# FFN weight loads two at a time behind x, block 0's projection moved to the last quarter of the last pair, and warm-up matmuls

### What is the reference?

```python
# hidden_states: (8, 4096, 1024) f32; 16 heads of 64; FFN width 4096
x = layernorm(x + attn(x))     # no scale or shift
x = layernorm(x + ffn(x))

def attn(x):
    q, k, v = split(x @ c_attn_kernel.T + c_attn_bias, 3)
    scores = einsum("bqhd,bkhd->bhqk", q / sqrt(64), k) + causal_bias
    return (softmax(scores) @ v) @ c_proj_kernel.T + c_proj_bias

def ffn(x):
    return gelu(x @ w1 + b1) @ w2 + b2      # exact gelu
```

### Which lines change?

The loads of x for blocks 0 and 1 and the bias add of block 0 are put ahead of w1 at g = 0 of the last pair. A w1 load waits for the one two before it, and each w2 load, in both halves, for the third-last weight load of the list. The attention rows of block 0 are loaded at g = 3. Its projection is put between the units from g = 6 at 0.9 credits per unit (from g = 4 at 0.45 before), with an empty step of 10 credits ahead of its transposes. The load of bqk waits for the first piece of x, and 30 matmuls of zeros with 512 columns stand at the head of the PE queue.

```diff
-    ld_bqk = sp.dma(slot("bqk"), bqk, bqk_d)
+    ld_bqk = sp.dma(slot("bqk"), bqk, bqk_d, first_x[0])
...
+    t_warm = dve.put(lambda: v.memset(sq[0], 0.0))
+
+    def warm():
+        for _ in range(30):
+            r = t.matmul(bank(6), ones, sq[0], start=True, stop=True)
+        return r
+    pe.put(warm, t_warm, t_ones)
...
         for f in range(8):
             ld_w1.append(pool.dma(
                 slot(f"w1_{f}"), w1[:, FF * f : FF * f + FF], w1_d[128 * f : 128 * f + 128, :],
-                wqk_done[NPAIR - 1], wv_done[3]))
+                wqk_done[NPAIR - 1], wv_done[3], ld_w1[f - 2] if f > 1 else None))
...
     def load_w2(lo, hi, *after):
...
-                w2_d[256 * c : 256 * c + 256, :].rearrange("(k p) c -> p k c", p=128), *after))
+                w2_d[256 * c : 256 * c + 256, :].rearrange("(k p) c -> p k c", p=128),
+                (ld_w1 + ld_w2)[-3], *after))
...
             if p == NPAIR - 1 and g == 0:
+                load_x(0)
+                load_x(1)
+                add_bias(0)
                 load_w1()
             if p == NPAIR - 1 and g == 1:
                 load_w2(0, 8, q2_done[NPAIR - 2])
-            if p == NPAIR - 1 and g == 4:
-                load_block(0)
-                load_x(1)
-                add_bias(0)
-                fill.extend(proj_steps(0, True) + turn_steps(0, True))
-                rate[0] = 0.45
+            if p == NPAIR - 1 and g == 3:
+                load_at(0)
+            if p == NPAIR - 1 and g == 6:
+                fill.extend(proj_steps(0, True) + [(10.0, lambda: None)] + turn_steps(0, True))
+                rate[0] = 0.9
```

### What did one profiled run look like?

One profiled execution on the slowest core, in us unless ns is written; L12 is line 12 of the kernel. 1 busy time (PEld: TensorE's weight loads), 2 busy tenths in 40 slices (PEclk: granted clock), 3 DMA queues, 4 the chain that ended last, 5 costly groups with the idle time before them and its releaser, 6 DMA issues.

```text
span 2405.9 us, 47060 instructions; the slowest of 8 cores (2392.9 to 2405.9 us)
## 1 busy us (share of the span) xinstructions
PE 2176.6 (90%) x20096; PEld 1324.6 (55%) x20096; DVE 772.4 (32%) x1924; ACT 1366.9 (57%) x1666; POOL 218.0 (9%) x181
## 2 busy tenths in 40 slices
PE   5997998999989999899828899999999999999997
PEld 3553654545546455455414466666666666666665
DVE  3434334333333443343202133222333222322221
ACT  1894888989999989999929522222222222222222
POOL 2000000000000000000100211111111111111110
PEclk9999999999999999999969899999999999999999
DMA  9500100001000000000690320111111111111000
GB/s 145 85 15 3 30 6 15 10 8 28 6 14 13 6 19 8 6 13 6 105 180 6 72 66 28 34 44 45 44 44 45 45 44 45 45 44 44 19 1 35
DMA packets 52553, 88.57 MB, mean 37 GB/s; under 512 B 3200, under 2 KB 35968, under 8 KB 51328
## 3 DMA queue, kind: packets, MB, share of 16 engines
q0 software_dynamic: 16784, 33.56, 9.0%
q1 hardware_dynamic: 35568, 52.00, 6.5%
HBM read 93.94 MB, written 25.17 MB: 50 GB/s over the span
## 4 chain that ended last, share of the span: by engine, by line
PE 79%; ACT 8%; DVE 8%; issue 2%; another core or an unknown queue 2%; DMA 1%; POOL 0%; POOLq 0%; DVEq 0%; ACTq 0%
PE ps L784 18%; PE ps L766 18%; PE ps L263 11%; PE ps L427 11%; PE ps L474 8%; ACT work L443 8%; PE ps L356 5%; PE ps L617 4%; DVE qkv L274 4%; DVE work L801 2%; PE ps L293 1%; DMA xT<-xb 1%; DVE stat L297 1%; PE ps L507 1%
## 5 line engine op out<-in xcount | busy, mean ns | idle before, releaser
L443 ACT ACTIVATE work<-ps,cb 128x1024 bf16<-128x1024 f32 (+3 forms) x1152 | 1122.0, 1053 | 205.9 <-PE ps L427 199.4
L774 ACT ACTIVATE work<-ps,b_s 128x256 bf16<-128x256 f32 x512 | 242.4, 474 | 785.8 <-PE ps L766 785.8
L784 PE MATMUL ps<-qkv,work 128*128 128x512 bf16 x2048 | 525.6, 379 | 21.3 <-DVE work L801 20.9
L766 PE MATMUL ps<-work,xT 128*128 128x256 bf16 x4096 | 532.3, 273 | 1.5 <-DVE work L511 1.5
L766 PEld LDWEIGHTS ps<-work,xT 128*128 128x128 bf16 x4096 | 401.4, 98 | 157.7 <-issue 1.8
L474 PEld LDWEIGHTS ps<-qkv,work 128*128 128x128 bf16 x8448 | 395.6, 98 | 159.8 <-issue 36.9
L427 PE MATMUL ps<-qkv 64*128 64x512 bf16 (+3 forms) x2304 | 433.6, 371 | 40.5 <-ACT work L443 36.0
L474 PE MATMUL ps<-qkv,work 128*128 128x65 bf16 x8448 | 441.9, 195 | 4.1 <-DVE work L493 2.3
L263 PE MATMUL ps<-xT,work 128*128 128x512 bf16 x1024 | 341.6, 387 | 67.9 <-DVE qkv L274 50.3
L784 PEld LDWEIGHTS ps<-qkv,work 128*128 128x128 bf16 x2048 | 198.0, 98 | 208.5 <-issue 29.0
L263 PEld LDWEIGHTS ps<-xT,work 128*128 128x128 bf16 x1024 | 79.6, 97 | 225.9 <-issue 213.2
(11 more groups left out here) (39 smaller groups left out, 730.7 us busy)
## 6 DMA issues: line engine op xcount, KB each, us to landing
work<-x SPq DMA_DIRECT2D x16, 1024.0 KB, 5.2
out<-work SPq DMA_DIRECT2D x16, 1024.0 KB, 4.0
attn_s<-work SPq DMA_DIRECT2D x64, 128.0 KB, 1.7
xT<-w POOLq DMA_DIRECT2D x8, 1024.0 KB, 33.3
qkv<-w POOLq DMA_DIRECT2D x16, 512.0 KB, 41.7
work<-attn_s SPq DMA_DIRECT2D x16, 512.0 KB, 6.3
xT<-xb POOLq DMA_DIRECT2D x7, 1024.0 KB, 45.5
work<-wqk POOLq DMA_DIRECT2D x7, 512.0 KB, 6.1
```

The lines of the kernel that those rows point to most:

```text
L443: lambda: sc.activation(pb, ps, AF.Exp, bias=cb[:, 8 * p + g : 8 * p + g + 1], scale=0.125),
L766: r = t.matmul(bank(4 + ui % 2)[:, 0:TB], w1[:, FF * f + 128 * hc : FF * f + 128 * hc + 128], x2T[b % 2][:, TB * f : TB * f + TB], start=f ...
L774: lambda: sc.activation(hbuf[ui % 4], bank(4 + ui % 2)[:, 0:TB], AF.Gelu, bias=b1[:, hc : hc + 1]),
L784: r = t.matmul(bank(2 * c + oh), hbuf[ui % 4][:, 128 * c : 128 * c + 128], w2[hc][:, 512 * oh : 512 * oh + 512], start=hc == 0, stop=hc == 31)
```

### How fast was the old version?

| | |
|---|---|
| time, median of 3 runs | 2406.9 us (2406.62 to 2408.01) |
| the profiled execution's own time | 2407.57 us |
| its span on the slowest core (core 1) | 2405.9 us |
| spans of all cores | 2392.9 to 2405.9 us |
| PE busy | 2176.6 us (90%) |
| ACT busy | 1366.9 us (57%) |
| DVE busy | 772.4 us (32%) |
| POOL busy | 218.0 us (9%) |
| granted TensorE clock, core 1 | 0.981 of full speed |

### What happened to the run time?

The kernel now needs 1.5% less time.

The changed kernel takes 2371.6 us, against 2406.8 us before: the ratio is 0.9849, with a 95% interval of 0.983 to 0.9869, so about 35 us less. One of the four executions behind this median ran with the cores of one die at a lower clock; the other three took 2368.6 to 2373.3 us, and all ratios, waits and stretches here are of executions, or of cores, without that.

What follows compares the result with a forecast made beforehand. The prediction took the exponentials, fed by PE's in-order queue, to pace the kernel until attention ends. It summed 2406.9 - 41.3 - 3 + 1 = 2363.6 us and predicted 2363 us, between 2355 and 2374.

Steps and rivals of the forecast that it cites:

- The whole 41.3 us should go: Last pair, block 0's first projection matmul: its wait for attention rows, 41.3 us in the chain, was to vanish entirely.
- Few weight loads in flight, x ahead of them and the attention rows fetched at g = 3 remove the collision: Last pair: the attention-row load sat behind a flood of weight loads; these changes and the later projection would save 41.3 us.
- The price of the bias add of block 1 behind gated loads, "1 us": FFN start: the add behind throttled w2 loads on the Pool queue may hold a PSUM bank, costing 1 us.
- The 3 us for moving the layer norm of block 0 away from the end of a group: Last pair: the layer norm held 4.4 us of the chain ahead of a division; moving the projection would save 3 us.
- The start brings nothing, its chain is 25.55 us of loading x: Kernel start: the chain is 25.55 us of x's DMA, which warm PE cycles can't shorten, so no gain.
- The rival: w1 and w2 loads: latency doesn't shrink with fewer in flight, so the FFN stalls near 69 us, 2433 us; chance 3%.

### Why was the prediction right in its number and wrong in part of its reasons?

**The main cause, outright.** The kernel gained 35 us because the output projection of block 0 (256 tokens of the tail) was put two query groups later in the last pair of heads, from g = 4 to g = 6, that is from about 1209 to about 1254 us. Its first matmul stands in PE's in-order queue and waits for attention rows from DRAM; that wait, 41.5 us on the slowest core and 35.9 to 44.9 us on the eight, stopped scores and exponentials behind it. Moving the projection alone, with every load left as it was, brought the kernel to 0.9809 of its time before (2362 us); putting the projection back alone in the changed kernel brought it to 0.999 (2407 us).

**"The whole 41.3 us should go": right in size.** No core of the changed kernel waits for these rows. The prediction, 2363 us between 2355 and 2374, was met with 2371.6 us, near its upper end. In part that is luck: it counted on several parts of the change at once, and the one that carries the gain was among them.

**"Few weight loads in flight, x ahead of them and the attention rows fetched at g = 3 remove the collision": the step that failed.** The prediction named these beside the later projection and didn't part them. The collision is still there. The fetch took 45.3 to 54.2 us on the eight cores before and 39.2 to 45.5 us after. With the limit on the weight loads added alone the kernel took 0.9997 of its time and PE waited 36.4 to 43.4 us; without the limit the changed kernel took 0.9828. The weight queue stayed full with two or three loads in it, and the weights and the loads that SP issues, the fetch among them, got about as many packets each (1464 and 1587 in 40 us with the limit, 1412 and 1379 without it). The new order of the loads and the earlier fetch are worth something: with them and the limit, but the projection back at g = 4, the wait was 20.3 to 28.7 us in place of 35.9 to 44.9. Which of them did that was not tried apart. Behind the late projection there is almost nothing left for them to gain: without them five cores didn't wait at all, and no core more than 6.7 us.

**The price of the bias add of block 1 behind gated loads, "1 us": right mechanism, size wrong by ten on the slowest core.** This add stands on the Pool queue behind eight w2 loads that wait for each other, and the eviction of a projection's PSUM bank needs it. On the slowest core (5) PE waited 7.5 us for the eviction, and the stretch from the first to the last matmul with w1 grew from 1031.0 us, on the same core before, to 1041.0 us. It is the largest error of a sum that came out 8 us too low. The rest of the 10 us lies around the wait: the matmuls behind it ran at half clock for a few microseconds. The view by stretches of time of the changed kernel, core 5 (stretch, length, busy us of PE, PEld, DVE, ACT and POOL, granted clock, DMA share, GB/s):

```profile
1344.00:1350.00 6.00, 0.00 (x0) 0.00 (x0) 0.00 (x0) 0.00 (x0) 3.04 (x2) 0.70 1.02 171
1350.50:1355.50 5.00, 4.60 (x15) 2.20 (x16) 2.40 (x6) 0.14 (x1) 4.71 (x3) 0.50 0.52 98
1356.00:1362.00 6.00, 6.00 (x38) 3.66 (x37) 2.48 (x4) 0.95 (x2) 3.76 (x3) 0.95 0.00 1
```

PE does nothing in the first stretch, is granted 0.50 (the level of 1.2 GHz) in the second and 0.95 in the third. The clock fell while PE was idle, in the first stretch. With the bias add put ahead of these loads, and nothing else altered, the wait was gone and the stretch 1030.3 to 1030.6 us on every core. In the changed kernel the wait was none on one core and 0.3 to 7.5 us on the others, and the slowest core was the one with the longest. In the whole time the price is shown less sharply: with the add ahead the ratio was 0.9831 in place of 0.9849, about 4 us, which the intervals don't part.

**The 3 us for moving the layer norm of block 0 away from the end of a group: about right in the net, with a loss beside it that I hadn't seen.** From the last projection matmul of q and k to the first FFN matmul, less the wait for the attention rows, the eight cores took 155.4 us on average before and 150.1 us with the late projection alone: 5.3 us gained. The changed kernel took 153.3 us, so 2.1 us gained. What differs between the two in this stretch is the loads (their order, the limit, the earlier fetch) and the early bias add of block 0; without the limit it was still 153.1 to 154.9 us on cores 0 to 3. That add now runs on Pool while DVE masks the diagonal of the first groups; before, it ran inside the long wait. The timeline of the changed kernel, core 5 (start us, us, engine, line, operation), has both:

```profile
1168.82 0.36 DVE L460 TENSOR_TENSOR work<-work,tri_s 128x128 bf16<-128x128 bf16 x2 [0.96 <-ACT work L450]
...
1169.38 4.82 POOL L584 TENSOR_TENSOR work<-work,bvb 128x1024 f32<-128x1024 f32 x2 [301.66 <-DMA work<-x]
1169.61 2.32 DVE L460 TENSOR_TENSOR work<-work,tri_s 128x128 bf16<-128x128 bf16 x2 [0.43 <-ACT work L450]
```

Two masks took 0.36 us just before Pool's add began and 2.32 us once it ran. The Trainium skill, "SBUF — State Buffer", section "Who interferes with whom", says that a DVE instruction with two SBUF inputs contends with a GpSimd instruction that reads SBUF; the trace agrees, with 2.32 against 0.36 us. In the chains of waits from 1155 to 1185 us this masking takes 3.6 to 5.9 us on every core of the changed kernel, and none or 0.36 us on those of the kernel before and of the one with the late projection alone. So it can be the whole of the 3.2 us (153.3 less 150.1); the add was not moved by itself to show it.

**"The start brings nothing, its chain is 25.55 us of loading x": right.** Taking the 30 warm-up matmuls at the start and the wait of the load of bqk out again gave the same ratio, 0.9849.

**The rival (2433 us: a load takes as long with few in flight, so w1 and w2 come too late for the FFN):** its premise failed for the weights, whose loads landed in 14.9 and 9.3 us, where they had taken 33.3 and 41.7; w1 and half of w2 were in by about 1260 us, well before the FFN at 1315. For the fetch on the other queue it was nearer to the truth than my own reading: with the limit alone the fetch took 49.2 us on the mean of the cores, as before (49.3).

Summed for core 5, before to after: start to last pair +2.2 us (within the spread between cores), last pair -43.9, FFN +10.0; together -31.7, and its spans differ by 31.9.

### What carries over to other kernels?

When an in-order queue stops at a load that shares the DMA engines with a bulk stream, move the use behind the landing. An earlier issue takes off the wait what it is earlier by (7.5 us here); one early enough to do the whole was not tried. Holding back the stream's number in flight did nothing here, since two or three loads kept its queue from running empty. A throttle that lives as waits in an engine's queue delays everything listed behind it, so list the small work that others wait for ahead of the gated loads. Of a change in several parts, run the parts: here one of them was the whole gain, the limit brought only a new wait, and the warm-up changed nothing in the time.

### What did the runs show of the hardware that wasn't expected?

Two DMA queues with work shared the engines by packets and not by bytes or by loads outstanding: 1412 to 1379 packets in 40 us with all loads issued at once, 1464 to 1587 with two or three in flight, at 76% to 25% of the engines' time in both and with about twice the bytes for the weights (5.07 to 2.57 MB, 4.97 to 2.74 MB). A Pool add of 128x1024 f32 stretched a pair of DVE masks from 0.36 to 2.32 us. After 7.5 us of idle the PE was granted half its clock and four matmuls of 512 columns took 1.71 us in place of 0.86. With a warm-up at the start, on core 0, two of the first matmuls took 0.59 us in place of 1.01, but after PE had waited for data again, 24 later ones took 4.45 us in place of 2.78.
